# Local attention: q, k and v projected from float16 parts of X and of the weights

### What is the reference?

```python
def _layer(x, wqkv, qs, ksc, wo, lg, lb, w1, b1, w2, b2):
    h = shift_token(x)            # features 64..127 come from the row before
    qkv = h @ wqkv                # 128 -> 1536
    q, k, v = jnp.split(qkv, 3, axis=-1)      # 8 heads of 64
    q = l2norm(q) * qs
    k = l2norm(k) * ksc
    q, k = rotary_xpos(q, k)
    o = local_attention(q, k, v)  # windows of 64, each sees itself and the one before
    x = x + o @ wo
    ...                           # LayerNorm and a gated feed-forward
```

### What was edited?

The qkv weights of both layers are split while f1 runs: ScalarE writes `high = f16(64 w)` and VectorE `low = f16(64 w - high)` in six pieces of 512 columns, in f1's second half, and four DMAs put the parts where the float32 weights were. X is split as it is turned: the four blocks go to four PSUM banks, ScalarE copies each half of a block to the float16 high part, and VectorE subtracts that from the PSUM block into the low part. Every projection becomes three float16 matmuls, and ScalarE's copies out of PSUM scale by 1/64. The feed-forward keeps the old transpose and clears its first column itself.

```diff
+class SplitTranspose:
+    BANKS = (2, 3, 4, 5)
...
+    def halves(self, b):
+        bk = self.BANKS[b]
+        return ((0, 64, slice(b * 512, (b + 1) * 512), self.k.bank(bk, p1=64)),
+                (64, 128, slice(b * 512 + 1, (b + 1) * 512 + 1), self.k.bank(bk, p0=64)))
...
+    def act(self, e):
+        for b in range(NB):
+            e.wait_ge(*self.done(b + 1))
+            for p0, p1, s_, src in self.halves(b):
+                i = e.activation(self.XP[0][p0:p1, s_], src, ACT.Copy)
+            i.then_inc(self.high.sem)
+
+    def dve(self, e):
+        for b in range(NB):
+            e.wait_ge(*self.high(b + 1))
+            for p0, p1, s_, src in self.halves(b):
+                i = e.tensor_tensor(self.XP[1][p0:p1, s_], src, self.XP[0][p0:p1, s_], ALU.subtract)
+            i.then_inc(self.low.sem)
...
 class Ternary:
@@ def act
+            if self.split and 17 <= n < 29 and n % 4 in (1, 2):
+                self.split.act(e, (n - 17) // 4 * 2 + n % 4 - 1)
@@ def dve
         for b in range(NB):
+            if self.split and b < 3:
+                self.split.dve(e, 2 * b)
+                self.split.dve(e, 2 * b + 1)
...
+class LocalWeights:
...
+    def act(self, e, n):
...
+        e.activation(high, src, ACT.Copy, scale=64.0).then_inc(self.high.sem)
+
+    def dve(self, e, n):
...
+        e.scalar_tensor_tensor(out=low, in0=src, scalar=64.0, in1=high, op0=ALU.mult, op1=ALU.subtract).then_inc(self.low.sem)
+
+    def sp(self, e):
+        e.wait_ge(*self.low(6))
+        for l in range(2):
+            for part, temp in zip(self.parts(l), self.temp):
+                e.dma_start(part, temp[:, l * 1536:(l + 1) * 1536]).then_inc(self.back.sem, 16)
+        e.wait_ge(*self.back(64))
...
 class LocalAttention:
-        self.zero = k.counter("la_zero", 2)
-        self.xt = ShiftedTranspose(k, before.rows if before else None)
+        self.zero = k.counter("la_zero", 3)
+        self.xt = SplitTranspose(k, before.rows if before else None)
@@ def pe
         self.xt.pe(e)
-        e.wait_ge(*self.ld.l2w(16))
-        e.wait_ge(*self.zero(2))
+        e.wait_ge(*self.split.back(64))
+        e.wait_ge(*self.zero(3))
@@ def pe_project
-        if not t:
-            self.xt.ready(e, NB - 1)
+        if t % 4 == 0:
+            self.xt.ready(e, t // 4)
...
-        e.matmul(k.bank(0), k.XT[:, s_], self.wqkv[:, 0:512], start=True, stop=True)
-        e.matmul(k.bank(1), k.XT[:, s_], self.wqkv[:, 512:1024], start=True, stop=True).then_inc(self.proj.sem)
+        for b in range(2):
+            m = self.three_parts(e, k.bank(b), t, b)
+        m.then_inc(self.proj.sem)
+
+    def three_parts(self, e, out, t, b):
+
+        for n, (p, q) in enumerate(((0, 0), (1, 0), (0, 1))):
+            m = e.matmul(out, self.xt.XP[p][:, t * 128:(t + 1) * 128], self.wp[q][:, b * 512:(b + 1) * 512], start=n == 0, stop=n == 2)
+        return m
@@ def pe_values
-        e.matmul(k.bank(6 + (t + 1) % 2), k.XT[:, t * 128:(t + 1) * 128], self.wqkv[:, 1024:1536], start=True, stop=True).then_inc(self.vproj.sem)
+        self.three_parts(e, k.bank(6 + (t + 1) % 2), t, 2).then_inc(self.vproj.sem)
@@ def pe_turn_heads
+        if not t:
+            self.xt.ready(e, NB - 1)
@@ def dve
         self.xt.dve(e)
         e.memset(self.PT[0:64, :, 128:192], 0.0).then_inc(self.zero.sem)
-        e.memset(k.XT[64:128, 0:1], 0.0).then_inc(self.zero.sem)
+        for part in self.xt.XP:
+            e.memset(part[64:128, 0:1], 0.0).then_inc(self.zero.sem)
...
```

More of the change, by code:

```diff
@@ L169, in sp_taps, with sp_later @@
         e.dma_start(self.k.W2[:, 0:1024], self.k.A["cw"].broadcast_to([P, 1024])).then_inc(self.cw.sem, 16)
-    def sp_later(self, e, after_moe, after_f1, tables, mamba_rows, kept, ff0, ff1, after_ff1):
+    def sp_later(self, e, after_moe, after_f1, split, tables, mamba_rows, kept, ff0, ff1, after_ff1):
         k, A = self.k, self.k.A
@@ L175, in sp_later @@
         e.dma_start(k.W0[:, 0:6228], A["l2w"]).then_inc(self.l2w.sem, 16)
+        split.sp(e)
         e.wait_ge(*after_f1.end(4))
@@ L271, in dve, with __init__, ready, pe @@
             e.tensor_copy(k.XT[0:64, b * 512:(b + 1) * 512], k.bank(b % 2, p1=64)).then_inc(self.lower.sem)
+class SplitTranspose:
+    BANKS = (2, 3, 4, 5)
+    def __init__(self, k, rows=None):
+        self.k, self.rows = k, rows
+        parts = k.XT[:, :].bitcast(F16)
+        self.XP = [parts[:, 0:T + 1], parts[:, T + 1:2 * T + 2]]
+        self.done = k.counter("x_transposed", 4)
+        self.high = k.counter("xs_high", 4)
+        self.low = k.counter("xs_low", 4)
+    def ready(self, e, b):
+        e.wait_ge(*self.low(b + 1))
+    def halves(self, b):
+        bk = self.BANKS[b]
+        return ((0, 64, slice(b * 512, (b + 1) * 512), self.k.bank(bk, p1=64)),
+                (64, 128, slice(b * 512 + 1, (b + 1) * 512 + 1), self.k.bank(bk, p0=64)))
+    def pe(self, e):
+        k = self.k
+        for b in range(NB):
+            if self.rows:
+                self.rows(e, b)
+            for j in range(4):
+                i = e.transpose(k.PS[:, self.BANKS[b], j * 128:(j + 1) * 128], k.X[:, 4 * b + j, :], k.eye)
+            i.then_inc(self.done.sem)
+    def act(self, e):
[5 more added lines that the diff above has]
+    def dve(self, e):
+        for b in range(NB):
+            e.wait_ge(*self.high(b + 1))
+            for p0, p1, s_, src in self.halves(b):
+                i = e.tensor_tensor(self.XP[1][p0:p1, s_], src, self.XP[0][p0:p1, s_], ALU.subtract)
+            i.then_inc(self.low.sem)
 def rsqrt(k, e, o, v, n, slot, step, at):
@@ L1266, with __init__ @@
     BY = [2.0 ** -7, 2.0 ** -14]
-    def __init__(self, k, W, aux, loaded, f, before, banks=(0, 1)):
+    def __init__(self, k, W, aux, loaded, f, before, split=None, banks=(0, 1)):
         self.k, self.W, self.loaded, self.f = k, W, loaded, f
@@ L1283, in __init__ @@
         self.XP = [wk(18944 + i * 1024, 1024).bitcast(F16) for i in range(2)]
-        self.before, self.xbanks = before, banks
+        self.before, self.xbanks, self.split = before, banks, split
         self.begin = Barrier(k)
@@ L1966, in pool, with __init__, parts, piece @@
         i.then_inc(self.made[l].sem)
+class LocalWeights:
+    def __init__(self, k, ld):
+        self.k, self.ld = k, ld
+        self.temp = [k.W0[:, a:a + 1536].bitcast(F16) for a in (6228, 6228 + 4096)]
+        self.high = k.counter("lw_high", 6)
+        self.low = k.counter("lw_low", 6)
+        self.back = k.counter("lw_back", 64)
+    def parts(self, l):
+        return [self.k.W0[:, l * 3114 + i * 768:l * 3114 + (i + 1) * 768].bitcast(F16) for i in range(2)]
+    def piece(self, n):
+        a, o = n // 3 * 3114 + n % 3 * 512, n * 512
+        return self.k.W0[:, a:a + 512], [t[:, o:o + 512] for t in self.temp]
+    def act(self, e, n):
+        src, (high, low) = self.piece(n)
+        if not n:
+            e.wait_ge(*self.ld.l2w(16))
+        e.activation(high, src, ACT.Copy, scale=64.0).then_inc(self.high.sem)
+    def dve(self, e, n):
+        src, (high, low) = self.piece(n)
+        e.wait_ge(*self.high(n + 1))
+        e.scalar_tensor_tensor(out=low, in0=src, scalar=64.0, in1=high, op0=ALU.mult, op1=ALU.subtract).then_inc(self.low.sem)
[5 more added lines that the diff above has]
+        e.wait_ge(*self.back(64))
 class LocalAttention:
     STEPS = 5
-    def __init__(self, k, ld, l, tables, before=None):
+    def __init__(self, k, ld, l, split, tables, before=None):
         self.k, self.ld, self.l, self.begin, self.before = k, ld, l, Barrier(k), before
         o0 = l * 3114
-        self.wqkv = k.W0[:, o0:o0 + 1536]
+        self.split, self.wp = split, split.parts(l)
         self.wo = k.W0[:, o0 + 1536:o0 + 2048].rearrange("p (k f) -> p k f", k=4)
@@ L2069, in pe_project @@
         k = self.k
-        s_ = slice(t * 128, (t + 1) * 128)
-        if not t:
-            self.xt.ready(e, NB - 1)
+        if t % 4 == 0:
+            self.xt.ready(e, t // 4)
         if t >= 3:
@@ L2202, in act_project @@
         e.wait_ge(*self.proj(t + 1))
-        e.activation(self.QK[t % 2].rearrange("p (b n) -> p b n", b=2), self.k.PS[:, 0:2, :], ACT.Copy).then_inc(self.qk.sem)
+        e.activation(self.QK[t % 2].rearrange("p (b n) -> p b n", b=2), self.k.PS[:, 0:2, :], ACT.Copy, scale=1.0 / 64).then_inc(self.qk.sem)
     def act_values(self, e, t):
@@ L2208, in act_values @@
         e.wait_ge(*self.vproj(t + 1))
-        e.activation(self.VV[t % 6], self.k.PS[:, 6 + (t + 1) % 2, :].rearrange("p (h d) -> p h d", h=8), ACT.Copy).then_inc(self.v.sem)
+        e.activation(self.VV[t % 6], self.k.PS[:, 6 + (t + 1) % 2, :].rearrange("p (h d) -> p h d", h=8), ACT.Copy, scale=1.0 / 64).then_inc(self.v.sem)
     def act_squares(self, e, t):
@@ L2475, in dve @@
         self.begin.meet(e)
+        e.memset(k.XT[64:128, 0:1], 0.0)
         self.xt.dve(e)
@@ L3154, in program @@
         l1 = DecayAttention(k, ld, moe.ln)
-        f1 = Ternary(k, k.W1[:, :], k.W0[:, 6228:11872], ld.f1w, "f1", l1.ln)
```

(8 more changed lines are left out.)

### What does the profiler show before the change?

One profiled execution on the slowest core, in us unless ns is written; L12 is line 12 of the kernel. 1 busy time (PEld: TensorE's weight loads), 2 busy tenths in 40 slices (PEclk: granted clock), 3 DMA queues, 4 the chain that ended last, 5 costly groups with the idle time before them and its releaser, 6 DMA issues.

```text
span 2587.4 us, 41156 instructions
## 1 busy us (share of the span) xinstructions
PE 2402.7 (93%) x14910; PEld 1121.3 (43%) x14910; DVE 1976.9 (76%) x3060; ACT 1475.6 (57%) x2630; POOL 1201.4 (46%) x985
## 2 busy tenths in 40 slices
PE   6799997998979978996899999999999999999898
PEld 5444445452346754775333334333343334333345
DVE  7798886328968846874788987889888987989742
ACT  5586664537548845883555554555545554555462
POOL 2211112207836623662256665566656665666740
PEclk9899998999989999998999999999999999999999
DMA  5000001010000000000100000000000000000000
GB/s 217 1 1 1 1 1 58 1 45 1 33 17 2 1 34 1 2 1 17 45 5 10 6 10 9 10 9 6 9 10 10 9 6 10 10 10 6 9 1 17
DMA packets 21143, 41.99 MB, mean 16 GB/s; under 512 B 10510, under 2 KB 12686, under 8 KB 19788
## 3 DMA queue, kind: packets, MB, share of 16 engines
q1 hardware_dynamic: 20940, 39.35, 4.3%
HBM read 34.90 MB, written 4.45 MB: 15 GB/s over the span
## 4 chain that ended last, share of the span: by engine, by line
PE 77%; DVE 12%; ACT 4%; issue 4%; POOL 2%; DMA 0%; DVEq 0%; POOLq 0%; ACTq 0%; SPq 0%
PE PS L2836 16%; PE PS L2827 15%; PE PS L1347 6%; PE PS L2799 5%; PE PS L2124 2%; PE PS L1329 2%; PE PS L768 2%; PE PS L769 2%; PE PS L770 2%; DVE NR L3047 1%; PE PS L2144 1%; PE PS L2782 1%; PE PS L2159 1%; PE PS L1364 1%; PE PS L2140 1%
## 5 line engine op out<-in xcount | busy, mean ns | idle before, releaser
L2946 ACT ACTIVATE WK<-PS 128x1024 f32<-128x1024 f32 x512 | 496.7, 1022 | 458.7 <-PE PS L2827 452.9
L3126 POOL TENSOR_TENSOR W<-W,WK 128x512 f32<-128x512 f32 x448 | 575.5, 1286 | 386.1 <-DVE W L3065 386.1
L3047 DVE TENSOR_REDUCE NR<-PS 128x2 f32<-128x1024 f32 x512 | 625.1, 1223 | 132.8 <-PE PS L2800 116.7
L2836 PE MATMUL PS<-WK,W 128*64 128x512 f32 x2048 | 494.1, 603 | 0.0
L2827 PE MATMUL PS<-WK 64*128 64x512 f16 (+1 forms) x4096 | 484.0, 376 | 0.6 <-issue 0.6
L3065 DVE TENSOR_TENSOR W<-W,WK 128x512 f32<-128x512 f32 x448 | 340.1, 761 | 9.6 <-ACT WK L2946 9.3
L2827 PEld LDWEIGHTS PS<-WK 64*128 64x128 f16 (+1 forms) x4096 | 199.0, 94 | 220.0 <-ACT WK L2946 6.5
L2836 PEld LDWEIGHTS PS<-WK,W 128*64 128x64 f32 x2048 | 124.1, 136 | 247.3 <-issue 169.9
L2362 POOL TENSOR_TENSOR WK<-WK 128x768 f32<-128x768 f32 (+1 forms) x64 | 147.4, 2322 | 113.7 <-DVE WK L2287 113.7
L2799 PE MATMUL PS<-WK 64*128 64x512 f16 x512 | 195.4, 382 | 4.3 <-DVE NR L3047 3.8
L2800 PE MATMUL PS<-WK 64*128 64x512 f16 x512 | 195.4, 382 | 0.0
(11 more groups left out here) (376 smaller groups left out, 4391.4 us busy)
## 6 DMA issues: line engine op xcount, KB each, us to landing
XB<-l_rdens SPq DMA_DIRECT2D x62, 128.0 KB, 2.9
W<-in_mw SPq DMA_DIRECT2D x8, 512.0 KB, 12.1
W<-in_l2w SPq DMA_DIRECT2D x1, 3114.0 KB, 11.6
W<-in_f1w SPq DMA_DIRECT2D x1, 2816.0 KB, 18.9
W<-in_l3w SPq DMA_DIRECT2D x1, 2816.0 KB, 10.2
W<-in_f3w SPq DMA_DIRECT2D x1, 2816.0 KB, 9.8
W<-in_mw SPq DMA_DIRECT2D x8, 256.0 KB, 12.3
la_second_tables<-W SPq DMA_DIRECT2D x1, 2048.0 KB, 6.3
```

The costliest lines, as they stand in the source:

```text
L2836: m = e.matmul(k.PS[64 * i:64 * i + 64, 4, :], self.V[:, kt, g, :], self.PTB[kt // 2 % 2][:, kt % 2, i, :], start=kt == 0, stop=kt == NT - 1)
L2946: e.activation(self.PTB[kt // 2 % 2][:, kt % 2, :, :], self.k.PS[:, 2 * (kt % 2):2 * (kt % 2) + 2, :], ACT.Exp, scale=1.0 / 64).then_inc(s ...
L3047: e.tensor_reduce(self.PM[ji % 2][:, u // 4, :, u % 4], self.k.PS[:, bk:bk + 2, :], AX.X, ALU.max).then_inc(self.maxes.sem)
L3126: e.tensor_tensor(ac, ac, p, ALU.add).then_inc(self.acc1.sem)
```

### What were the times without the change?

| what | us |
|---|---|
| median of 3 runs (2589.17 to 2591.69) | 2589.72 |
| the profiled execution's own time / its span | 2589.21 / 2587.4 |
| PE, DVE, ACT, POOL busy over the span | 2402.7, 1976.9, 1475.6, 1201.4 |
| local attention 0, first transpose to last output product | 738.2 to 936.7 |
| local attention 1, the same | 989.9 to 1185.9 |
| PE, DVE, ACT, POOL busy in 1044.4 to 1152.0 (107.6 us, local attention 1) | 107.60, 86.94, 95.45, 73.53 |
| granted TensorE clock in that stretch, share of full speed | 1.00 |

### What happened to the run time?

The kernel needs nearly the same time, 0.21% less.

The changed kernel took 2586.74 us in the median of 20 runs (2579.08 to 2590.94), the kernel before 2590.54 us in 20 runs beside it (2588.63 to 2597.77). The ratio is 0.9979 with a 95% interval of 0.9971 to 0.9987: faster by 5.4 us (3.4 to 7.5) by the ratio, 3.8 us by the medians. The profiled execution of the changed kernel took 2583.65 us, its span is 2581.9 us.

The account below looks back on a forecast made before the run. TensorE was taken to bound most of each local attention layer; 7 us gained less 2 us of later start, in two layers, gave 10 us, or 2580 us, between 2575 and 2587.

Parts of the forecast that it names:

- The size of the matmuls: Local attention, TensorE, each tile: nine float16 matmuls take 1.96 us in place of three float32 projections at 2.58 us.
- The count of passes: Local attention: about eleven or twelve projections in each layer lie where TensorE bounds, 7 us of gain a layer.
- A pass should fall by 0.62 us to about 10.2 us, which still lies above ScalarE's 9.6.: Steady local attention: a pass of 10.84 us falls by 0.62 us, with TensorE still the bound over ScalarE's busy time.
- The start: Start of each local attention layer: first projection 3.3 us later, shorter first projections give back 1.3 us; cost 2 us.
- The sum: Both local attention layers: later first projections less what shorter ones give back, 2 us a layer, 4 us in all.
- The splitting of the weights: In f1, where VectorE and ScalarE idle beside TensorE: making the float16 weight parts should cost nothing.
- The strongest way to no gain: Local attention: ScalarE's round through shared banks paces passes, gaining 0.1 to 0.2 us each; 2592 us (within 0.2%: 0.17).

### Why was the prediction right in direction and too large?

**The main cause.** The change made the kernel 5.4 us faster (ratio 0.9979, interval 0.9971 to 0.9987) since the projections hold TensorE for less time in the stretch where TensorE sets the pace: a pass over one tile went from 10.84 to 10.37 us, and from a layer's first output product to its last the traces show 5.4 us less in local attention 1 (151.58 to 146.18), 5.3 us in local attention 0. A later start of each layer took 2.6 and 1.5 us of that back. What is left is 6.6 us in the two layers, and the rest of the program took 1.1 us more in that trace. The forecast was 10 us and 2580 us; the measured 2586.74 us lies at the upper edge of its range, 2575 to 2587.

**The size of the matmuls held.** The forecast put nine float16 matmuls at 1.96 us in place of three float32 ones at 2.58 us. They take 1.29 us for q and k and 0.75 us for the values, 2.04 us; but the float32 product of the values had held the chain for 1.06 us, not 0.86, so that TensorE's own work fell by 0.73 us a pass, more than forecast. The count of passes held too: 5.4 us at 0.47 us a pass are 11.5 passes, and the forecast had eleven or twelve.

**The step that failed: "A pass should fall by 0.62 us to about 10.2 us, which still lies above ScalarE's 9.6."** It compared TensorE with the busy time of the next engine, one engine at a time. The pass stopped at 10.37 us, in a ring over three engines of which none is full: GpSimd scales the probabilities and multiplies by the sines (7.39 us), then VectorE clamps the squared norms and takes a row maximum, ScalarE takes exponentials, VectorE reciprocals, and GpSimd may start again (2.96 us). The link from GpSimd back to VectorE is no wait in the program. The clamp, 16 elements a row and 0.17 us when alone, took 1.05 us in the median, and each of the 29 clamps that started beside one of GpSimd's products ended within 0.05 us of that product's end. The Trainium skill, "SBUF — State Buffer", section "Who interferes with whom", says that VectorE's tensor_scalar, which the clamp is, can in its two-port modes take the SBUF port pair that VectorE shares with GpSimd, and that the second to ask then waits until the first is done; the trace agrees, with those ends. That it is the port which holds the clamp is inferred from the ends that coincide and from that page; no run changed the port alone. With the clamp left out the pass fell to 10.11 us with TensorE busy for all of it, and the ratio to the kernel before from 0.9979 to 0.9938. So that the clamp is a link of what paced the pass is shown by a run.

**The ring had been there before.** In the kernel before, TensorE's 10.84 us hid it: with the clamp left out there the pass did not move. By the times the clamp did cost something there, ahead of the steady passes: that kernel's ratio was 0.9974, and local attention 0 became 2.6 us shorter before its first output product. So of the 0.0041 by which the ratio fell when the clamp was left out of the changed kernel, 0.0026 came without the ring too; the ring rests on the pass that went from 10.37 to 10.11 us, not on the ratio.

**The start.** The forecast said that the first projection would come 3.3 us later and that shorter first projections would give back 1.3 us, a cost of 2 us a layer. It came 3.6 us later in local attention 0 and 4.1 us later in local attention 1, where VectorE's subtractions took 1.42 us a block and not 1.3, and the first began 1.30 us behind ScalarE and not 1.1; the cost up to the first output product was 1.5 and 2.6 us. The sum held, 4.1 us against 4, in part by luck, as the projections came later than forecast and more was given back (2.1 and 1.5 us). But this cost was no need of the change: the projection of the first tile waited behind the split of all 16 tiles only since the fills of zeros stood last in VectorE's order. With the fills first, the two layers together fell by a further 11.3 us in the traces and the ratio to 0.9930. From the first transpose to the first output product they then took 43.1 and 41.1 us, less than the 46.9 and 44.5 us before the change.

**The splitting of the weights** was said to cost nothing. Alone in the kernel before it gave a ratio of 1.0001 (0.9987 to 1.0014).

**The strongest way to no gain** was said to be a pace set by ScalarE's round through the PSUM banks that projections and scores share, so that a pass gives only 0.1 to 0.2 us. A ring did set the pace, but through GpSimd, and it kept back 0.26 us of the 0.73 us.

**What is not settled.** The single times of the changed kernel spread over 12 us. Mamba took 2.75 us more and the start of the last attention 2.90 us less in its trace than before, at other granted clocks (0.91 against 0.96, 1.00 against 0.62). Mamba's longer time came also with Mamba and all that comes ahead of it unchanged (97.15 us, against 94.33 and 97.08), so it needs no change to explain it; what sets it in one run was not tried. The shorter start of the last attention is not tied to the change either: in the changed kernel without the clamp the granted clock there was 0.61, as low as before the change. Of the 10.6 us that leaving out the clamp brought in the changed kernel, by the ratios, the traces place 6.2 us in the two layers; the rest is not placed.

### What carries over to other kernels?

When the busiest engine gets less work, the next limit need not be the next busiest engine: follow one buffer or one result round all engines until it returns, and add up that ring; a link of it can be an instruction that ends with another engine's although the program has no wait between the two. A wait set ahead of a whole loop should name the first thing that the loop needs; here the order of three small fills behind a long split was worth twice what the change itself brought. A split into three float16 parts gains only as much as three float16 matmuls are shorter than one float32 one (0.65 against 0.86 us here), and the making of the parts has to lie where it is not waited for.

### What did the runs show of the hardware that was not expected?

A VectorE instruction on 128 x 16 elements took between 0.17 and 1.22 us, the long ones ending within 0.05 us of a GpSimd instruction that had started ahead of them. A float32 matmul of 512 columns took 0.86 us of the chain for q and for k, and 1.06 us for the values, which come behind products of only 64 columns; the three float16 matmuls for the values took 0.75 us, 0.10 us more than three times 0.215. The surplus is about one record of a weight load in either case (0.19 to 0.21 us for float32, 0.10 us for float16 in the traces), which a short product ahead of it may not cover; that reading is inferred, no run tried it.
